# Layer 0's correlation chain first, layer 1's weight folds after it

### Which function is being tuned?

```python
# layer 0: autocorrelation attention; the head mean turns it into one score row per batch
q = (queries @ Wq + bq).reshape(B, Lq, H, DK)          # queries: LayerNorm(x)
k = (keys @ Wk + bk).reshape(B, Lk, H, DK)             # keys, values: the context, 77 rows
v = (values @ Wv + bv).reshape(B, Lk, H, DK)
k = jnp.pad(k, pad)                                    # to 1024 rows, and v likewise
c = qf.real * kf.real + 1j * -(qf.imag * kf.imag)      # qf, kf: rfft over time
corr = jnp.fft.irfft(c, n=Lq)
mean_value = jnp.mean(corr, axis=(1, 2))
weights, delay = jax.lax.top_k(mean_value, top_k)      # 13 delays of 1024
tmp_corr = jax.nn.softmax(weights, axis=-1)
agg = jnp.einsum('bk,bkhdl->bhdl', tmp_corr, gathered) # v rolled by each delay
out = out @ Wo + bo
# layer 1: 16 heads of 64; the kernel folds W_Q K^T and V W_O of each head beforehand
Q, K, V = X_Q @ W_Q, X_KV @ W_K, X_KV @ W_V
E = jnp.einsum('bhqd,bhkd->bhqk', Q, K)                # = x . (W_Q K^T)
A = jax.nn.softmax(E / jnp.sqrt(jnp.float32(KEY_SIZE)), axis=-1)
Y = jnp.einsum('bhqk,bhkd->bhqd', A, V) @ W_O          # = A . (V W_O)
```

### Which lines change?

In the first block the chain of layer 0 runs through first, with its folds of values and output weights moved between the first chunks; the keys and values of rounds 0 and 1 come near its end; the eight rounds of layer 1 follow `correlation`. VectorE now computes the statistics of the next chunk before it normalises the present one. The first three weights and two chunks of x are loaded first, and ScalarE copies layer 0's keys before it issues the first loads of layer 1.

```diff
--- before.py
+++ after.py
@@ -250,11 +250,18 @@
             with nc.Block() as block:
                 @block.sync
                 def _(sp):
-                    for name, dst in (("ctxT", ctxT), ("wk0", wk0), ("wqT0", wqT0), ("wv0", wv0), ("wo0", wo0)):
+                    def load_x(c):
+                        sp.dma_start(x[:, c * CT:(c + 1) * CT, :], x_v[:, c * CT:(c + 1) * CT, :]).then_inc(x_in[c], 16)
+
+                    for name, dst in (("ctxT", ctxT), ("wk0", wk0), ("wqT0", wqT0)):
                         sp.dma_start(dst[:], io[name].rearrange("(k p) n -> p k n", p=P)).then_inc(w0_in, 16)
                     sp.dma_start(bias0[:], io["bias0"].rearrange("p (a k) -> p a k", a=3)).then_inc(w0_in, 16)
-                    for c in range(CHUNKS):
-                        sp.dma_start(x[:, c * CT:(c + 1) * CT, :], x_v[:, c * CT:(c + 1) * CT, :]).then_inc(x_in[c], 16)
+                    load_x(0)
+                    load_x(1)
+                    for name, dst in (("wv0", wv0), ("wo0", wo0)):
+                        sp.dma_start(dst[:], io[name].rearrange("(k p) n -> p k n", p=P)).then_inc(bo_in, 16)
+                    for c in range(2, CHUNKS):
+                        load_x(c)
                     for b in range(B):
                         sp.dma_start(vwo0[S:S + 1, b, :], io["bo0"].rearrange("(a n) -> a n", a=1)).then_inc(bo_in, 16)
                     sp.dma_start(htab[:], io["htab"].rearrange("(c p) n -> p c n", p=P)).then_inc(htab_in, 16)
@@ -320,6 +327,11 @@
                             act.dma_start(vwo_d[:, h * S:(h + 1) * S, :].rearrange("b s n -> s b n"),
                                           vwo1[:, m % 2, hh, :, :]).then_inc(vo1_stored[m % 2], 16)
 
+                    act.wait_ge(w0_in, 64)
+                    for m in range(KD):
+                        act.wait_ge(fold_mm, m + 1)
+                        act.activation(kT0[:, m, :], bank[:, m, 0:BS], ACT.Identity, bias=bias0[:, 1, m:m + 1])\
+                           .then_inc(kT0_ready, 1)
                     for m in range(NH):
                         load_heads(m)
                     act.dma_start(wgu0[:], io["wgu0"].rearrange("(k p) n -> p k n", p=P)[:, :, E0 * 2 * P:])\
@@ -327,16 +339,6 @@
                     act.dma_start(wd0[:], io["wd0"].rearrange("(u p) n -> p u n", p=P)[:, E0:, :])\
                         .then_inc(ffn0_w_in, 16)
                     act.dma_start(wr0[:], io["wr0"].rearrange("(k p) n -> p k n", p=P)).then_inc(ffn0_w_in, 16)
-                    act.wait_ge(w0_in, 96)
-                    for m in range(KD):
-                        act.wait_ge(fold_mm, m + 1)
-                        act.activation(kT0[:, m, :], bank[:, m, 0:BS], ACT.Identity, bias=bias0[:, 1, m:m + 1])\
-                           .then_inc(kT0_ready, 1)
-                    for m in range(KD):
-                        act.wait_ge(fold_mm, KD + m + 1)
-                        act.activation(vT0[:, m, :], bank[:, 2 + m, 0:BS], ACT.Identity, bias=bias0[:, 2, m:m + 1])\
-                           .then_inc(vT0_ready, 1)
-                    act.wait_ge(fold_out, 3)
 
                     def scores(c):
                         if c + 1 < CHUNKS:
@@ -375,17 +377,21 @@
                             load_heads(m + NH)
 
                     ln_evict_job(act, 0, 0)
-                    keys_values(0)
+                    act.wait_ge(fold_out, 3)
                     for c in range(CHUNKS):
                         scores(c)
-                        if c % 2:
-                            keys_values((c + 1) // 2)
-                            fold_heads(c // 2)
-                    for m in range(CHUNKS // 2, CHUNKS):
-                        if m + 1 < CHUNKS:
+                        if c == 0:
+                            for m in range(KD):
+                                act.wait_ge(fold_mm, 2 * KD + 1 + m + 1)
+                                act.activation(vT0[:, m, :], bank[:, 4 + m, 0:BS], ACT.Identity, bias=bias0[:, 2, m:m + 1])\
+                                   .then_inc(vT0_ready, 1)
+                    keys_values(0)
+                    keys_values(1)
+                    for m in range(CHUNKS):
+                        if 0 < m and m + 1 < CHUNKS:
                             keys_values(m + 1)
                         fold_heads(m)
-                        if m == CHUNKS - 2:
+                        if m == 2:
                             act.wait_ge(nm_ready, 1)
                             act.activation(expm, mean[:], ACT.Exp, bias=negmax[:, 0:1]).then_inc(ex_ready, 1)
                     for par in range(2):
@@ -396,26 +402,29 @@
                 @block.vector
                 def _(dve):
                     step = Chain(dve, d1, passed)
-                    for m in range(KD):
-                        dve.wait_ge(fold_mm, 2 * KD + m + 1)
-                        dve.tensor_copy(wqk0[:, m, :], bank[:, 4 + m, 0:BS]).then_inc(fold_out, 1)
-                    dve.wait_ge(fold_mm, 3 * KD + 1)
-                    dve.tensor_copy(bqk[:], bank[0:S, 6, 0:B]).then_inc(fold_out, 1)
-                    for b in range(B):
-                        dve.wait_ge(vwo_mm, b + 1)
-                        dve.tensor_copy(vwo0[0:S, b, :], bank[0:S, 4 + b, 0:D]).then_inc(vwo_out, 1)
-                    dve.wait_ge(tg_ready, 1)
-
-                    for c in range(2):
+                    def first_stats(c):
                         dve.wait_ge(x_in[c], 16)
                         ln_stats_job(dve, c, c, c % 2)
-                        ln_norm_job(dve, c, c, c % 2)
+
+                    for m in range(KD):
+                        dve.wait_ge(fold_mm, KD + m + 1)
+                        dve.tensor_copy(wqk0[:, m, :], bank[:, 4 + m, 0:BS]).then_inc(fold_out, 1)
+                    first_stats(0)
+                    dve.wait_ge(fold_mm, 2 * KD + 1)
+                    dve.tensor_copy(bqk[:], bank[0:S, 6, 0:B]).then_inc(fold_out, 1)
+                    ln_norm_job(dve, 0, 0, 0)
+                    first_stats(1)
                     for c in range(CHUNKS):
                         if c + 2 < CHUNKS:
-                            dve.wait_ge(x_in[c + 2], 16)
-                            ln_stats_job(dve, c + 2, c + 2, c % 2)
-                            ln_norm_job(dve, c + 2, c + 2, c % 2)
-                    dve.wait_ge(bo_in, 64)
+                            first_stats(c + 2)
+                        if c + 1 < CHUNKS:
+                            ln_norm_job(dve, c + 1, c + 1, (c + 1) % 2)
+                        if c == 2:
+                            for b in range(B):
+                                dve.wait_ge(vwo_mm, b + 1)
+                                dve.tensor_copy(vwo0[0:S, b, :], bank[0:S, 4 + b, 0:D]).then_inc(vwo_out, 1)
+                    dve.wait_ge(tg_ready, 1)
+                    dve.wait_ge(bo_in, 96)
                     dve.wait_ge(vwo_out, B)
                     dve.tensor_scalar(vwo0[:], vwo0[:], tg[0:S + 1, 0:1], None, ALU.mult).then_inc(vwo_out, 1)
 
@@ -451,13 +460,12 @@
 
                 @block.tensor
                 def _(pe):
-                    pe.wait_ge(w0_in, 96)
-                    for base, w in ((0, wk0), (2, wv0)):
-                        for m in range(KD):
-                            for k in range(KD):
-                                last = pe.matmul(bank[:, base + m, 0:BS], w[:, k, m * P:(m + 1) * P], ctxT[:, k, :],
-                                                 start=k == 0, stop=k == KD - 1)
-                            last.then_inc(fold_mm, 1)
+                    pe.wait_ge(w0_in, 64)
+                    for m in range(KD):
+                        for k in range(KD):
+                            last = pe.matmul(bank[:, m, 0:BS], wk0[:, k, m * P:(m + 1) * P], ctxT[:, k, :],
+                                             start=k == 0, stop=k == KD - 1)
+                        last.then_inc(fold_mm, 1)
                     pe.wait_ge(kT0_ready, KD)
                     for m in range(KD):
                         for k in range(KD):
@@ -469,13 +477,24 @@
                             last = pe.matmul(bank[0:S, 6, b:b + 1], kT0[:, k, b * S:(b + 1) * S], bias0[:, 0, k:k + 1],
                                              start=k == 0, stop=k == KD - 1)
                     last.then_inc(fold_mm, 1)
-                    pe.wait_ge(vT0_ready, KD)
-                    pe.wait_ge(fold_out, 3)
-                    for b in range(B):
-                        for k in range(KD):
-                            last = pe.matmul(bank[0:S, 4 + b, 0:D], vT0[:, k, b * S:(b + 1) * S], wo0[:, k, :],
-                                             start=k == 0, stop=k == KD - 1)
-                        last.then_inc(vwo_mm, 1)
+
+                    def first_values():
+                        pe.wait_ge(bo_in, 96)
+                        pe.wait_ge(fold_out, 3)
+                        for m in range(KD):
+                            for k in range(KD):
```

(40 more changed lines are left out.)

### What did one profiled run look like?

One profiled execution on the slowest core, in us unless ns is written; L12 is line 12 of the kernel. 1 busy time (PEld: TensorE's weight loads), 2 busy tenths in 40 slices (PEclk: granted clock), 3 DMA queues, 4 the chain that ended last, 5 costly groups with the idle time before them and its releaser, 6 DMA issues. The chain is left out here.

```text
span 1314.1 us, 22544 instructions
## 1 busy us (share of the span) xinstructions
PE 995.4 (76%) x5721; PEld 813.9 (62%) x5721; DVE 729.9 (56%) x2489; ACT 478.7 (36%) x1782; POOL 643.4 (49%) x678
## 2 busy tenths in 40 slices
PE   4889956999998599904778888788887777299820
PEld 3455625877787599903667767666666666288610
DVE  2500125566665277602678888888888887234310
ACT  0443231222222255503545555555544554022200
POOL 0200011554455366646576555666656654357782
PEclk9988866888888799955989999999999998699965
DMA  9444341443342365568542311110000000299967
GB/s 309 130 134 131 92 127 46 128 143 107 98 146 87 115 172 177 155 156 205 85 83 53 135 45 40 40 40 30 16 10 9 8 8 13 72 301 267 185 72 140
DMA packets 125593, 141.65 MB, mean 108 GB/s; under 512 B 14211, under 2 KB 113502, under 8 KB 125522
## 3 DMA queue, kind: packets, MB, share of 16 engines
q1 hardware_dynamic: 71986, 78.46, 19.8%
q0 software_dynamic: 31712, 46.46, 16.2%
q10 hardware_dynamic: 21824, 15.88, 4.3%
HBM read 74.96 MB, written 80.30 MB: 118 GB/s over the span
## 5 line engine op out<-in xcount | busy, mean ns | idle before, releaser
L1502 POOL DMA_INDIRECT slots_d<-rows,place x128 | 129.4, 1011 | 171.6 <-DVE place L1704 135.7
L1547 ACT ACTIVATE att<-bank,mx 128x77 f32<-128x77 f32 x512 | 157.6, 353 | 0.0
L1547 ACT ACTIVATION_READ_ACCUMULATOR att<-bank,mx 128x1 f32 x512 | 120.7, 236 | 0.0
L807 POOL DMA_INDIRECT y_d<-rows,targets x78 | 75.9, 973 | 52.3 <-issue 29.0
L1791 PE MATMUL bank<-vwo_hi,attT_hi 128*128 (+1 forms) x320 | 93.6, 292 | 0.9 <-issue 0.2
L1792 PE MATMUL bank<-vwo_lo,attT_hi 128*128 (+1 forms) x320 | 90.4, 282 | 0.0
L1793 PE MATMUL bank<-vwo_hi,attT_lo 128*128 (+1 forms) x320 | 90.3, 282 | 0.0
L1791 PE MATMUL bank<-wqk_hi,xa_hi 128*128 (+2 forms) x192 | 79.0, 411 | 0.0
L1565 ACT ACTIVATE xbT<-bank 128x256 f32<-128x256 f32 x32 | 12.3, 385 | 175.0 <-PE bank L1871 175.0
L1834 PE MATMUL bank<-ident,att 128*128 128x128 f32 x320 | 54.7, 310 | 26.5 <-DVE attT_lo L1622 26.5
L781 POOL DMA_INDIRECT slots_d<-rows,place x64 | 64.1, 1001 | 15.3 <-issue 14.2
(11 more groups left out here) (317 smaller groups left out, 3195.7 us busy)
## 6 DMA issues: line engine op xcount, KB each, us to landing
expert_gate_up<-in_wgu SPq DMA_DIRECT2D x40, 256.0 KB, 3.8
rows<-slots_d SPq DMA_DIRECT2D x39, 260.0 KB, 3.0
slots_d<-zrow SPq DMA_DIRECT2D x8, 1040.0 KB
expert_rows<-slots_d SPq DMA_DIRECT2D x32, 260.0 KB, 3.8
x_res<-y_d POOLq DMA_DIRECT2D x16, 512.0 KB, 7.8
expert_down<-in_wd SPq DMA_DIRECT2D x40, 128.0 KB, 4.4
wqk_d<-wqk ACTq DMA_DIRECT2D x32, 154.0 KB, 2.7
vwo_d<-vwo ACTq DMA_DIRECT2D x16, 308.0 KB
```

What stands on the lines that cost most here:

```text
L807: pool.indirect_dma_start(y0_d, bass.IndirectOffsetOnAxis(ap=tgt0[:, s % NY0, b:b + 1], axis=0), y_rows(s, b), None, bounds_check=T * K0 - ...
L1502: pool.indirect_dma_start(slots_d, bass.IndirectOffsetOnAxis(ap=place[:, 1 - par, k:k + 1], axis=0), rows[:, 1 - par, k, :], None, bounds_ ...
L1547: last = act.activation(att[:, par, h * S:(h + 1) * S], bank[:, a, i * S:(i + 1) * S], ACT.Exp, bias=mx[:, par, 1, h:h + 1], accum_out=den ...
```

### How fast was the old version?

| | before |
|---|---|
| time, median of 3 runs | 1314.84 us (1313.76 to 1318.13) |
| time of the profiled execution | 1315.84 us |
| its span | 1314.1 us |
| busy in the span: PE, DVE, ACT, POOL | 995.4, 729.9, 478.7, 643.4 us |
| first work of the second block (ACT L816) | 187.51 us |
| PE busy, 0 to 180 us | 147.85 us |
| transposes of chunk 0 (PE L182) | 30.84 to 32.78 us |
| scores of chunk 7 (PE L487) | 104.24 to 106.15 us |
| delay sums of batches 2 and 3 (PE L524) | 130.18 to 140.66 us |
| `correlation` (PE L535, L538) | 150.96 to 158.96 us |
| weights of the delays ready (DVE L449) | 174.08 us |

### What was predicted before the run?

The first block was taken as bound by TensorE and ScalarE alternating, with ScalarE also issuing DMAs. Last stores near 95 + 91 + 8 = 194 us against 180.5, less 3 for overlap: 10 us slower, 1325 us, between 1311 and 1338.

### Faster or slower?

Slower: a run takes 1.5% more time than it did.

| | before | after |
|---|---|---|
| time, median of 8 runs each | 1316.7 us | 1337.08 us |
| ratio, 95% interval | | 1.0154 [1.0134, 1.0174] |
| span of the profiled execution | 1314.1 us | 1336.8 us |
| PE and ACT busy in it | 995.4, 478.7 us | 1016.6, 477.0 us |
| first block ends (first work of ScalarE in the second) | 187.51 us | 209.68 us |

The kernel became 1.5% slower. The first block grew by 22.2 us in the traces and everything behind it by 0.5, so the whole loss lies in the first block.

What follows compares the result with a forecast made beforehand.

Steps and rivals of the forecast that it cites:

- The rounds would start near 95 us: First block: layer 0's chain, priced by its TensorE work and some 4 us of waits, lets the eight rounds start near 95 us.
- The scores of chunk 0, forecast near 27 us: Start of first block: ScalarE's 11 us of load issues precede the first xnT copy; scores start near 27 us, not 36.7.
- A round's issues on ScalarE: Layer 1's rounds: 5.6 us copies to stores plus 6.6 until ScalarE works again; 13.2 us per loading round, 9.7 otherwise.
- TensorE would idle over 3 us in each round: Layer 1's rounds, first block: only keys_values is left to TensorE during ScalarE's issues, so it idles over 3 us each round.
- The low clock behind each gap would add about 1 us a round: Layer 1's rounds: copies slow after idle gaps, about 1 us a round, 8 in all; 3 taken back for optimism about overlap.
- Later blocks stay as they are: Everything behind the first block: no change in time.
- The fast outcome: First block: chain without waits, rounds by 82 us at fast clock, last stores at 173, kernel 1308 us; chance of faster 0.15.

### Why was the prediction right or wrong?

The prediction was 1325 us, 10 slower than its starting point of 1315; measured was 1337.08 against 1316.7, 20.4 slower. The direction held, and so did the mechanism: rounds that stand alone pay for ScalarE's DMA issues and for a lower clock of TensorE behind the waits. The size was half of what came, because the clock's part was put at 5 us and was 19. The time stands inside the range by 1 us (upper end 1338).

The main cause of the measured outcome: the eight rounds of layer 1's folds were put where nothing else is left for TensorE, while ScalarE's list still holds each round's DMA issues. TensorE then waits for ScalarE in six of the eight rounds, 1.6 to 5.05 us each time, and behind the wait it runs the rest of the round at the lower clock (8.3 to 8.9 us from first copy to stores instead of 5.6). The first block, where all eight rounds lie, ended at 209.7 us instead of 187.5. With the rounds alone put back between the chunks and everything else of the change kept, the kernel took 1315.92 us where the kernel before took 1320.42 (ratio 0.9955 [0.9919, 0.9990], against 1.0154): the placement costs about 26 us. With each round's stores and the later loads issued by SyncE instead, the changed order took 1289.24 us (0.9763 [0.9730, 0.9797]), its round period fell from 15.7 to 8.7 us, and it beat the old order with the same move (1300.9 us, 0.9832 [0.9809, 0.9856]). So the order costs what it does because of the issues, and of the low clock that comes with waiting for them.

Step by step:

- **The rounds would start near 95 us.** They started at 93.0: right. The scores of chunk 0, forecast near 27 us, began at 28.2, but not for the reason given. ScalarE's load issues, which were to hold them up, ended at 22.4 us; TensorE was waiting for VectorE's normalised rows, 4.2 us ahead of the first transposes and 2.5 us ahead of the second. That number was near by luck.
- **A round's issues on ScalarE, with nothing on TensorE to cover them, cost 6.6 us from stores to next copy where weights are loaded, 13.2 us for such a round, 91 us to the last stores with the exponential.** Right. With idle matmuls in the gaps, which kept the clock up and changed nothing on ScalarE, a loading round came every 12.5 to 13.3 us (14.0 with the exponential in it), and the rounds took 96 us, some 4.5 of them still the low clock's: round 6 took 2.7 us more for its copies than at full clock, and round 7 1.9.
- **TensorE would idle over 3 us in each round.** It did so in one (5.05 us). In five more it waited 1.63 to 2.75 us, and in round 6 not at all; but the shorter waits cost the clock as well.
- **The low clock behind each gap would add about 1 us a round, 8 us, of which 3 us would come back through overlap.** This is the step that failed, a term that was mis-sized: 5 us was counted and it measured 19. Six of the eight rounds took 8.3 to 8.9 us from first copy to stores instead of 5.6. The sum closes with it: the rounds started at 93.0 us, took 90.6 without this excess and 19.0 for it, and the last stores started at 202.6, where 95 + 91 + 8 - 3 = 191 was forecast. The kernel before already had a round behind such a gap: round 7, with TensorE idle for 3.05 us ahead of it, took 8.9 us. The prediction quoted that and took a third of its excess, without a reason for the third or a row for the 3 us. With the whole excess in six rounds the sum gives 95 + 91 + 6 x 3.3 = 206 us. What the trace shows is that the clock did come back each time, but only behind the round's copies: four matmul entries took 1.30 us ahead of a wait, the next four 2.42 behind it, and the first four of the next round, just ahead of the next wait, 1.30 again.
- **Later blocks stay as they are.** Right: 1126.6 and 1127.1 us.
- **The fast outcome, rounds from 82 us at full clock, 1308 us.** It didn't come, for both of its conditions failed: 93.0 us, and a granted clock of 0.67 over the rounds.

That it is the gaps that make the clock low in the rounds, and not too much work, is shown by filling them: idle matmuls in the gaps, added work whose result is not read, took the kernel from a ratio of 1.0154 to 1.0048 [1.0023, 1.0073], about 14 us, with the granted clock over the rounds at 0.93 instead of 0.67. The Trainium skill, "TensorE: Matmul & The Clock Gate", section "HAM oscillation — how this bites in real kernels", describes a kernel in which every burst of matmuls starts at the lower clock because of the wait for a DMA ahead of it. By that pattern each round would pay again, and the trace agrees, with six slow rounds out of eight; the waits here are for ScalarE.

How the 22.2 us of the first block divide is shown in part. Filling the gaps gave back some 14; that is the low clock's part at least, as the filled kernel still had a slow round 6 and a slower round 7. That the remaining 8 are the uncovered issues and what is left of the low clock, less what the earlier start and the vanished stalls between the chunks gave back, is argued; the runs don't split them. The new head (order of loads and statistics, first keys ahead of the load issues, value fold between the chunks), with the rounds put back, is worth 0.45% with an interval from 0.1 to 0.8%. That is 6 us, less than the 8.9 us by which its first scores come earlier, because the value fold and the first keys and values were mostly moved behind them: the first copies of round 0 start at 44.3 us instead of 45.3.

### What carries over to other kernels?

Before independent work is gathered into a stretch of its own, look at what it was covering: here the chunks, delay sums and correlation ran on TensorE while ScalarE issued DMAs, and the gathered rounds had nothing in their place. An engine's DMA issues are time in its list, here 6.4 us in a round whose copies take 5.6; move them to an idle queue first, and then compare the orders, since the verdict turned round with it. And when a row of the profile shows what a stretch costs behind an idle gap, price every repetition that will have such a gap with the whole of that row.

### What did the runs show of the hardware that was not expected?

- Issuing ten DMAs (four and two stores, four loads) holds ScalarE for 6.2 to 7.4 us, 0.4 to 1.8 us each, during which its copies don't run. The Trainium skill, "DMA: Bandwidth & Descriptors", section "Rules for kernel authors", says that spreading DMAs over the issuing engines only saves sequencer issue time. The trace agrees that this is what is saved, and here, with the low clock that went with the waits, it was 51 us of 1337 in one order and 22 of 1320 in the other; the higher rate, 200 GB/s instead of 105, follows from the shorter rounds.
- TensorE was at the lower clock behind a wait of only 2.4 us. Timeline of the kernel after, round 2: four entries ahead of the wait and four behind it. The granted clock is 1.00 over the first and 0.50 over the copies behind the wait (123.7 to 132.1 us). A wait of 1.63 us in the kernel after (round 4) and one of 1.08 us in the kernel with filled gaps (round 6) were also followed by the lower clock.

```profile
119.95 1.30 PE L529 MATMUL bank<-kT,wqT 64*128 64x308 f32 x4
...
123.69 2.42 PE L529 MATMUL bank<-kT,wqT 64*128 64x308 f32 x4 [2.44 <-ACT wqk L368]
```

- A wait is not the only thing that the lower clock followed. In the kernel before, TensorE is busy without a pause in the delay sums of batch 1, 32 entries with outputs of two columns; the granted clock is 0.96 from 114.5 to 117.0 us and 0.50 from 117.0 to 119.4, and the four entries behind them take 2.40 us, where the same four took 1.20 at 105.99.

```profile
105.99 1.20 PE L497 MATMUL bank<-ctxT,wk 128*128 128x308 f32 x4
...
114.58 5.00 PE L524 MATMUL bank<-signs,skew 77*128 77x2 f32 x32
119.44 2.40 PE L497 MATMUL bank<-ctxT,wk 128*128 128x308 f32 x4
```

- TensorE's busy time rose with the loss (from 995.4 to 1016.6 us, with 5721 matmuls in either profile), since matmuls at the lower clock count for longer. A busier engine was here a sign of a slower one; only the granted clock beside it told which.
